# The inverse transform of a window attention: permutation by a transpose, the transform added in PSUM

### Which function is being tuned?

```python
# x is (4, 64, 64, 64); first layer: attention along each row
q, k, v = x @ wq + bq, x @ wk + bk, x @ wv + bv
x = gamma * softmax(q @ k.T) @ v + x
# second layer: windows of 8x8 = 64 tokens, 8 heads of width 8
shortcut = x
xw = windows(layernorm(x))                      # (windows, 64 tokens, 64 channels)
out = attention(xw, bias)                       # softmax(q k^T * scale + bias) v
xf = rfft(xw, axis=tokens); xf = concat(xf.real, xf.imag)
outf = attention(xf)
xr = irfft(complex(outf), n=64, axis=tokens)
xa = (out + xr) @ proj_w.T + proj_b
x = shortcut + unwindow(xa)
h = gelu(layernorm(x) @ fc1_w.T + fc1_b)
return x + h @ fc2_w.T + fc2_b
```

### What does the change do?

The inverse step made two products for each half of the columns: the token result against a permutation matrix (0 and 1, the first half of `idft`), and the transformed result against the inverse transform (its second half), summed in PSUM. Now the token result is transposed against the identity, with the permuted order written by the output's access pattern, and the product with the inverse transform is added to what lies in PSUM. The constants lose the 128 columns of the permutation matrix.

```diff
-          ("bk1_heads", 16), ("proj_w", 128), ("proj_b", C), ("dft", 128), ("idft", 256),
+          ("bk1_heads", 16), ("proj_w", 128), ("proj_b", C), ("dft", 128), ("idft", 128),
...
             for q in range(2):
-                for beta in range(2):
-                    last = pe.matmul(ps_i[:, q * 128:(q + 1) * 128], on[:, par, beta, q * 128:(q + 1) * 128],
-                                     K["idft"][:, beta * 128:(beta + 1) * 128], start=beta == 0, stop=beta == 1)
+
+                pe.transpose(ps_i.rearrange("p (q r a c) -> p q a r c", q=2, r=8, a=2)[:, q, :, :, :],
+                             on[:, par, 0, q * 128:(q + 1) * 128], K["ident"])
+                last = pe.matmul(ps_i[:, q * 128:(q + 1) * 128], on[:, par, 1, q * 128:(q + 1) * 128],
+                                 K["idft"], start=False, stop=True, skip_group_check=True)
             last.then_inc(y_made, 1)
...
-    idft = np.zeros((2, N, 2, 128))
+    idft = np.zeros((2, N, 128))
     for p in range(128):
         dft[p, a[p], :] = forward[token[p]]
-        idft[a[p], token[p], 0, p] = 1
-        idft[a[p], :, 1, p] = back[:, token[p]]
+        idft[a[p], :, p] = back[:, token[p]]
```

More of the change, by code:

```diff
@@ L1649, in shape_tables @@
     dft = np.zeros((128, 2, N))
-    idft = np.zeros((2, N, 2, 128))
+    idft = np.zeros((2, N, 128))
     for p in range(128):
         dft[p, a[p], :] = forward[token[p]]
-        idft[a[p], token[p], 0, p] = 1
-        idft[a[p], :, 1, p] = back[:, token[p]]
+        idft[a[p], :, p] = back[:, token[p]]
     gain = (1 + back.sum(0))[token]
     jrev = np.tile(np.eye(N)[::-1], (2, 2))
-    return {"ident": np.eye(128), "dft": dft.reshape(128, 128), "idft": idft.reshape(128, 256),
+    return {"ident": np.eye(128), "dft": dft.reshape(128, 128), "idft": idft.reshape(128, 128),
             "gain": np.tile(gain, (128, 1)), "jrev": jrev}
```

### Where does the old version spend its time?

The page is one execution under the profiler, slowest core; times in us unless marked ns, Lnnn a source line. Parts: engine busy times, 40 slices in busy tenths (PEclk is TensorE's granted clock), DMA queues, the critical chain, the costliest instruction groups (busy, mean ns, idle before and its releaser), DMA issues.

```text
span 743.4 us, 39992 instructions
## 1 busy us (share of the span) xinstructions
PE 693.5 (93%) x15200; PEld 534.4 (72%) x15200; DVE 586.6 (79%) x1510; ACT 478.8 (64%) x995; POOL 295.5 (40%) x389
## 2 busy tenths in 40 slices
PE   8899998888999999999999999999999999879995
PEld 6567665566788888887888878888888888635542
DVE  3478787767888888888888888888888889867672
ACT  2455553445766777677767777677767774568884
POOL 6355564742342324332342324332433332334443
PEclk9999998769999999999999999999999999989998
DMA  4345453422222222232223222232223222012222
GB/s 99 79 103 122 110 120 71 98 65 52 54 68 67 67 49 59 61 77 49 53 64 74 56 49 64 60 74 49 55 64 76 52 49 53 2 26 50 50 51 52
DMA packets 95332, 48.25 MB, mean 65 GB/s; under 512 B 66376, under 2 KB 94024, under 8 KB 95288
## 3 DMA queue, kind: packets, MB, share of 16 engines
q1 hardware_dynamic: 91352, 43.33, 25.1%
q0 software_dynamic: 3392, 4.18, 2.5%
q10 hardware_dynamic: 544, 0.13, 0.1%
HBM read 9.81 MB, written 8.42 MB: 25 GB/s over the span
## 4 chain that ended last, share of the span: by engine, by line
PE 53%; DVE 16%; SPq 16%; issue 7%; DMA 4%; DVEq 1%; ACT 0%; POOL 0%; POOLq 0%
PE bank L1012 13%; PE bank L1029 11%; SPq L1441 8%; PE bank L999 5%; DVE below_max L1147 4%; DVE nmax L1131 4%; PE bank L989 4%; PE bank L934 3%; SPq L371 3%; PE bank L955 3%; PE bank L907 2%; PE bank L909 2%; PE bank L908 2%; SPq L392 1%; SPq L377 1%
## 5 line engine op out<-in xcount | busy, mean ns | idle before, releaser
L1147 DVE TENSOR_TENSOR below_max<-bank,nmax 128x1024 f32<-128x1024 f32 x128 | 156.7, 1225 | 8.4
L1308 ACT ACTIVATE probs_t<-bank 128x512 f32<-128x512 f32 x256 | 139.0, 594 | 32.1 <-PE bank L1012 31.0
L1012 PE MATMUL bank<-consts_a_sb,below_max 128*128 128x128 f32 x1024 | 138.8, 279 | 2.9 <-DVE below_max L1147 2.2
L1029 PEld LDWEIGHTS bank<-v,probs_t 128*64 128x64 f32 (+1 forms) x6144 | 109.7, 120 | 27.8 <-ACT probs_t L1308 12.8
L1012 PEld LDWEIGHTS bank<-consts_a_sb,below_max 128*128 128x128 f32 x1024 | 115.8, 143 | 13.3 <-issue 4.1
L1029 PE MATMUL bank<-v,probs_t 128*64 128x18 f32 (+1 forms) x6144 | 123.0, 196 | 1.9 <-ACT probs_t L1308 1.9
L1131 DVE TENSOR_REDUCE nmax<-bank 128x16 f32<-128x1024 f32 x64 | 78.1, 1220 | 40.8 <-PE bank L999 40.8
L832 POOL TENSOR_TENSOR q_parts<-q,q_parts 128x512 f16<-128x512 f32 x32 | 37.0, 1158 | 161.9 <-ACT q_parts L1274 161.9
L826 POOL TENSOR_TENSOR tokens_lower<-tokens_c,tokens_upper 128x512 f16<-128x512 f32 x32 | 37.3, 1165 | 129.7 <-ACT tokens_upper L1262 129.5
L1135 DVE TENSOR_REDUCE tile_max<-bank 128x16 f32<-128x1024 f32 x64 | 78.1, 1220 | 5.4 <-PE bank L999 4.6
L999 PEld LDWEIGHTS bank<-k_rows,q_rows 32*64 32x64 f16 x4096 | 42.9, 107 | 29.6 <-issue 27.7
(11 more groups left out here) (168 smaller groups left out, 1384.1 us busy)
## 6 DMA issues: line engine op xcount, KB each, us to landing
k_rows<-k_parts SPq DMA_DIRECT2D x120, 128.0 KB, 2.7
q_rows<-q_parts SPq DMA_DIRECT2D x128, 64.0 KB, 2.1
x_in<-x_rows SPq DMA_DIRECT2D x32, 128.0 KB, 2.3
x_rows<-x SPq DMA_DIRECT2D x32, 128.0 KB, 2.3
q_rows<-q_parts SPq DMA_DIRECT2D x128, 32.0 KB, 1.9
out<-y SPq DMA_DIRECT2D x96, 32.0 KB
xw<-x_rows POOLq DMA_DIRECT2D x62, 32.0 KB, 2.4
xw<-x_rows SPq DMA_DIRECT2D x62, 32.0 KB
```

Of the source, the lines that this page charges most:

```text
L1012: last = pe.transpose(ps_pt[h2][:, n * 128:(n + 1) * 128], below[:, u % 2, h2, n * 128:(n + 1) * 128], K["ident"])
L1029: last = pe.matmul(ps_o[lo:lo + rows, head * NV:(head + 1) * NV], probs_t[:, u % 2, h2, tile * 128 + lo:tile * 128 + lo + rows], vw[:, par ...
L1147: dve.tensor_tensor(below[:, u % 2, :, :].rearrange("p h (n j) -> p (h n) j", j=N), ps_pair(u), nmax[:, u, :, :].rearrange("p h n -> p (h ...
L1308: act.activation(probs_t[:, u % 2, h2, :], ps_pt[h2], ACT.Exp).then_inc(probs_ready, 1)
```

### What were the times without the change?

| | before |
|---|---|
| median of 3 runs | 740.43 us |
| profiled execution, its own time | 744.97 us |
| its span | 743.4 us |
| TensorE busy (PE) | 693.5 us, 93% |
| TensorE weight loads (PEld) | 534.4 us, 72% |
| VectorE busy (DVE) | 586.6 us, 79% |
| ScalarE busy (ACT) | 478.8 us, 64% |
| GpSimd busy (POOL) | 295.5 us, 40% |
| 300 to 400 us: PE, DVE busy | 98.36 us, 87.00 us |
| granted TensorE clock, 190 to 650 us | 1.00 |

### What was predicted before the run?

It took TensorE's queue and VectorE's score chain together as the bound. From 740.4 us it took about 1.5 us (half the strips at 0.1 us, 1.6 us, plus some tenths for the last strip), giving 739.0 us, range 733.5 to 743.

### Did it help?

Change in run time: -0.65%.

The changed kernel took 737.66 us (median of 21 runs, 734.65 to 740.59) against 741.65 us for the kernel before on the same chip (21 runs). The ratio is 0.9935, 95% interval 0.9915 to 0.9954: faster by 4.8 us (741.65 times 0.0065), between 3.4 and 6.3 us (741.65 times 0.0046 and 0.0085). The two medians by themselves lie 4.0 us apart, inside that interval.

A forecast was written before the change was run, and what follows sets the result against it.

The forecast's parts named there:

- Off the path, to be swallowed by waiting: Between unit 0's scores and unit 1's transposes VectorE runs without a break, so most of the 7.1 us saving becomes TensorE waiting.
- the gain: Over the strips: nothing where TensorE already waits, perhaps 0.1 us in the other half, 1.6 us together.
- some tenths for the last strip: Last strip, whose inverse step stands alone: the shorter step adds some tenths of a microsecond to the gain.
- The saving of the step: Inverse step on TensorE: two of eight passes go, 0.11 us each, 0.22 us a strip, 7.1 us over 32 strips.
- 26 waits and 6.7 us: Waits counted before TensorE's transposes of unit 1 in the kernel before, as sign that TensorE already waits there.
- TensorE's queue as the pace throughout: Rival: TensorE's queue sets the pace, so the whole 7.1 us come back, 733.3 us; chance 0.11 for over 1% faster.

### Why was the prediction right in its mechanism and small in its size?

**The main cause.** The change shortens the inverse step on TensorE from 0.99 to 0.72 us, and most of this is given back in the same strip, because VectorE's chain of maximum, subtraction, residual sum, statistics and normalisation runs beside it and ends last: a wait of 0.25 us in one strip and 0.52 us in the next (where the loop, of two strips a turn, jumps back) stands ahead of TensorE's transposes of unit 1, where it was 0 and about 0.2. 29 strips took 434.37 us instead of 437.62, a gain of 3.25 us, 0.11 us a strip. What shows that the rest went to VectorE: with its four statistics instructions (`bn_stats`) moved out of that stretch, the change was worth 10.2 us in the same strips (437.53 to 427.32 us). In whole runs the time relative to the kernel before was 1.0009 with that move alone and 0.9843 with the move and the change.

**Off the path, to be swallowed by waiting: held.** The prediction let VectorE's chain end last between the scores of unit 0 and the transposes of unit 1, and so let about 1.5 us of a possible 7 come through. It said 739.0 us; 737.66 us was measured, 4.8 us less than the kernel before on the same chip (3.4 to 6.3 us). That the time came within 1.4 us is in part luck: the 740.43 us from which the forecast started, the median of three runs, was 1.2 us below the 741.65 us of 21 runs, and the gain was about three times the forecast 1.5.

**The term that was mis-sized: the gain.** It counted nothing in strips in which TensorE waits already and 0.1 us in the others, 1.6 us, and some tenths for the last strip; it then took off 1.5, less than these terms add up to. The loop gave 3.25 us. By the starts of the step, a strip in which the loop turns went from about 15.39 to 15.33 us and the other from 14.88 to 14.74 us, so about 0.06 and 0.14 us. The 0.06 was overlooked: VectorE's residual sum needs the projection, which TensorE makes from the inverse step's result, and it starts 0.06 us sooner behind the subtraction (1.14 us after the subtraction's start, where it was 1.20; with the step lengthened again by an extra product it was 1.19). So the chain that was taken to be VectorE's alone had a link through TensorE. The rest of the 0.14 lies behind that stretch: VectorE's maximum of unit 2 had waited 0.22 us for its scores, and no longer does.

**The saving of the step: 0.28 us, not 0.22.** A pass is one matmul instruction of TensorE: an fp32 product shows two, a transpose one, so the step went from eight to six. The forecast took off two passes of 0.11 us (0.22 us in 32 strips is 7.0 us, which it gave as 7.1). The rest lies between the step's first and second pass, 0.21 us apart when a product comes first and 0.165 us when a transpose does. It fits the weight load with which the step begins, 139 ns for a transpose against 186 ns for a product: with a product put ahead of the transposes, so that the passes were eight again and a product's load came first, that distance was 0.21 us and the step 0.99 us as before. That the load is the reason was not tried by itself. The records alone would not tell even the 0.22: a transpose has a record of 273 ns, a pass of a product one of 275 ns, and what counts is that they follow each other every 0.11 us. The Trainium skill, on the page "TensorE: Matmul & The Clock Gate", section "Part 4: PE-mode transpose", has about 275 ns for one 128x128 transpose (in bf16) inside a kernel; the 273 ns here, in fp32, agree.

**Waits counted twice.** The prediction counted 26 waits and 6.7 us ahead of TensorE's transposes of the scores in the kernel before. That was a misreading: the view lists the same halt for the matmul and for its weight load. By the timeline it was about one halt in every second strip, in those where the loop turns. The conclusion did not hang on the count.

**The rival named there, TensorE's queue as the pace throughout: refuted.** By it 7.1 us would have come back, more than the interval's 6.3. An extra fp32 product of 128 columns, put into the changed kernel's inverse step, cost 2.7 us; the same product in unit 2, behind the stretch that VectorE ends, cost 9.0 us. In the loop alone it was 3.06 and 8.73 us. A busy share of 98% did not mean that the time goes by TensorE's work.

**What moving VectorE's work alone showed.** Without the change, moving the four statistics instructions was worth nothing (437.53 against 437.62 us): two paths of nearly the same length meet at the maximum of unit 2, one by TensorE's order up to the scores of unit 2, one by VectorE's own order. The change shortens the first, the move the second. One alone gives 3.25 us, the other 0.1 us, both 10.3 us (437.62 less 427.32). The Trainium skill, "Perfetto Trace Analysis", section "Optimization Strategies", advises to optimise the engines on the critical path that the matmul engine waits for; with the change in place the runs agree, with 7.05 us of the loop, and without it there was nothing to win.

**What stays open.** Of the 4.8 us, the 29 strips account for 3.25, the next two for 0.33 (18.20 to 17.88 us), and the last inverse step for up to 0.28. That makes 3.9 us, within the interval of 3.4 to 6.3 us. About 1 us is not assigned; no run separates it from the granted clock, which in the stretch before the loop was 0.80 in one profile and 0.84 in the other. Open is also why TensorE gets faster just behind the shortened step: from its products of unit 3 with the values to its next scores it took 1.07 instead of 1.21 us where the loop turns, and 0.74 instead of 0.78 us in the other strips. With the step lengthened again it was 1.20 and 0.78 us, so it goes with the step.

### What carries over to other kernels?

When two engines take turns, ask at the next meeting point which arrives later and by how much: work taken from one engine is worth no more than the distance to the other path and what that path itself gains by it, here 0.06 to 0.14 of 0.28 us. Two changes that are each worth little may be worth much together (0.1 and 3.25 us alone, 10.3 us both), so a move that measured nothing should be tried again once the other path is shorter. To find out whether an engine sets the pace in a stretch, put the same small piece of work into two places of its order and compare: here 2.7 and 9.0 us for one product.

### What was not expected of the hardware?

- One more fp32 product of 128x128, put behind the fp16 scores, lengthened TensorE's order by 0.27 us (0.72 to 0.99 us) in one place and took 0.32 us of it in the other, not the 0.22 us of its two passes at the pace of a longer run of them.
- The turn of the loop adds about 0.5 us to a strip (15.39 against 14.88 us); in the changed kernel with the statistics moved, VectorE no longer ends last there, and 0.4 us of it is left (14.98 against 14.57 us).
